# Two matmuls on a tile of ones ahead of each early piece of the second attention

**Profiler page.** The page is one execution under the profiler, slowest core; times in us unless marked ns, Lnnn a source line. Parts: engine busy times, 40 slices in busy tenths (PEclk is TensorE's granted clock), DMA queues, the critical chain, the costliest instruction groups (busy, mean ns, idle before and its releaser), DMA issues.

```text
span 331.2 us, 6251 instructions; the slowest of 8 cores (323.1 to 331.2 us)
## 1 busy us (share of the span) xinstructions
PE 255.1 (77%) x2497; PEld 147.7 (45%) x2497; DVE 194.1 (59%) x449; ACT 166.6 (50%) x280; POOL 24.4 (7%) x58
## 2 busy tenths in 40 slices
PE   7687606999987259656879678778778599999992
PEld 2363404566544235203445423333335346677772
DVE  4872824787811968089675888885740418222246
ACT  2847602556565235004335667778878354443341
POOL 4000040000001700001100000000000000000000
PEclk9899555999999858955555999999999679999997
DMA  6467998022000005770880000000000000000001
GB/s 161 113 202 193 191 141 146 5 66 71 3 3 2 1 0 176 216 178 7 250 251 8 3 3 0 3 2 2 3 3 2 0 0 3 0 2 0 0 2 32
DMA packets 22051, 20.25 MB, mean 61 GB/s; under 512 B 4480, under 2 KB 19008, under 8 KB 22016
## 3 DMA queue, kind: packets, MB, share of 16 engines
q1 hardware_dynamic: 16966, 15.55, 17.5%
q10 hardware_dynamic: 5056, 4.29, 7.1%
HBM read 13.83 MB, written 5.87 MB: 59 GB/s over the span
## 4 chain that ended last, share of the span: by engine, by line
PE 59%; DVE 21%; DMA 9%; ACT 6%; issue 4%; SPq 1%; DVEq 0%; ACTq 0%
DVE Mhalf L1000 10%; PE ps L971 10%; PE ps L1304 9%; PE ps L1328 8%; PE ps L956 5%; PE ps L934 4%; DMA Qst<-MT 4%; PE ps L707 3%; ACT work L1057 3%; PE ps L690 2%; PE ps L662 2%; DMA was<-in_w_assign 2%; PE ps L230 2%; PE ps L702 2%; PE ps L685 2%
## 5 line engine op out<-in xcount | busy, mean ns | idle before, releaser
L1057 ACT ACTIVATE work<-ps 128x512 f32<-128x512 f32 x128 | 69.5, 595 | 49.6 <-PE ps L956 49.0
L1000 DVE TENSOR_REDUCE Mhalf<-ps 128x2 f32<-128x1024 f32 x64 | 75.9, 1222 | 29.2 <-PE ps L934 28.9
L770 ACT ACTIVATE work<-ps 128x512 f32<-128x512 f32 x48 | 27.9, 599 | 33.3 <-PE ps L685 18.9
L731 DVE TENSOR_REDUCE Mneg<-ps 128x4 f32<-128x768 f32 x32 | 30.2, 958 | 23.3 <-PE ps L664 22.5
L934 PE MATMUL ps<-Qst,Q 51*128 51x512 bf16 x128 | 28.6, 469 | 14.2 <-DVE Mhalf L1000 11.2
L971 PE MATMUL ps<-work,Vst 128*32 128x128 f32 (+1 forms) x704 | 38.6, 358 | 0.2 <-ACT work L1057 0.2
L1344 ACT ACTIVATE work<-ps,b1T 128x512 f32<-128x512 f32 x32 | 21.6, 686 | 29.1 <-PE ps L1304 28.4
L956 PE MATMUL ps<-Q,Qst 51*128 51x128 bf16 (+1 forms) x352 | 27.9, 269 | 7.2 <-ACT work L1057 7.1
L1304 PE MATMUL ps<-hT,W 128*128 128x512 f32 x64 | 30.9, 629 | 1.0 <-ACT hT L1259 1.0
L1328 PEld LDWEIGHTS ps<-W,work 128*128 128x128 f32 x256 | 29.7, 192 | 3.3 <-issue 3.1
L1328 PE MATMUL ps<-W,work 128*128 128x128 f32 x256 | 29.7, 275 | 0.0
(11 more groups left out here) (199 smaller groups left out, 296.0 us busy)
## 6 DMA issues: line engine op xcount, KB each, us to landing
W<-in_W SPq DMA_DIRECT2D x1, 2048.0 KB, 10.9
Qst<-k_parts SPq DMA_DIRECT2D x8, 192.0 KB, 3.5
k_parts<-work SPq DMA_DIRECT2D x3, 384.0 KB, 3.4
Qst<-in_c_qrows ACTq DMA_DIRECT2D x1, 1024.0 KB, 18.9
q_parts<-work SPq DMA_DIRECT2D x2, 384.0 KB, 3.3
k_parts<-work SPq DMA_DIRECT2D x3, 256.0 KB, 3.7
Qst<-q_parts SPq DMA_DIRECT2D x4, 192.0 KB, 7.2
Kst<-k_parts SPq DMA_DIRECT2D x4, 192.0 KB, 7.9
```

The source lines that it names most:

```text
L731: dve.tensor_reduce(v.Mneg[s][:, :].rearrange("p (j t) -> p j t", j=J)[:, :, k], banks[:, :, 0:2 * (P + NCL)].rearrange("p a (j n) -> p a ...
L770: act.activation(v.ring[n % RING][:, :], v.ps[:, 4 + n % 2, :], ACT.Exp, scale=SCALE)\
L1000: dve.tensor_reduce(highest, banks, AX.X, ALU.max, negate=True).then_inc(S["slot_free"], 1)
L1057: act.activation(v.ring[n % RING][:, :], v.ps[:, 4 + n % BANKS, :], ACT.Exp, scale=SCALE)\
```

**Starting point.**

| | us |
|---|---|
| time, median of 3 runs | 336.73 (331.41 to 346.89) |
| time of the profiled execution | 333.03 |
| its span, core 1 (slowest) | 331.2, mean granted clock 0.856 |
| span of core 0 | 326.5, mean granted clock 0.880 |
| span of core 2 (shortest) | 323.1, mean granted clock 0.890 |
| PE / DVE / ACT busy, core 1 | 255.1 / 194.1 / 166.6 |

**Task.**

```
h = _layernorm(x, ln1_g, ln1_b)
q, k, v = jnp.split(h @ w_qkv + b_qkv, 3, axis=-1)        # 16 heads of 8
scores = jnp.einsum('bqhd,bkhd->bhqk', q, k) / np.sqrt(DK)
attn = jax.nn.softmax(scores, axis=-1)
o = jnp.einsum('bhqk,bkhd->bqhd', attn, v).reshape(B, S, D)
x = x + o @ w_o + b_o
...
x + moe(_layernorm(x, ln2_g, ln2_b))                      # top 2 of 8 experts
```

**Patch.** Before each of the first 36 uses of a slot, where the use is a piece, TensorE does two matmuls of 128x128 ones by 128x512 ones into the first bank of the slot, after the wait for the slot and before the piece overwrites it.

```diff
@@ def attend2(A, v):
+    WARMING = 36
     LEAD, TURN_LEAD = 6, 3
@@ def tensor(pe): if kind == "piece":
                 if k == 0:
                     pe.wait_ge(v.stacked2[g], loads_of(g))
                 banks = free_slot()
+                if n1 < WARMING:
+                    keep_busy(pe, v, n1 % 2 * 2, 2)
                 t, jp, half = k // 4, k // 2 % 2, k % 2
                 for i in range(2):
                     rows = slice(64 * i, 64 * i + KROWS)
```

**Outcome.** Slower: a run takes 1.4% more time than it did.

The change made the kernel slower: the ratio of after to before is 1.014, 95% interval 1.009 to 1.019. The profiled execution went from 333.03 to 336.1 us. The span of the slowest core went from 331.2 to 334.3 us, and that of core 0 from 326.5 to 333.3 us, although the granted clock went up on every core, from 0.856 to 0.895 before to 0.898 to 0.927 after.

A forecast was written before the change was run, and what follows sets the result against it. The prediction took the second attention's first half as held by VectorE's row maxima and, between them, TensorE. On core 1, minus 5.8 us and plus 1.5 us net minus 4.3: from 333 to 328.5 us, range 323 to 335.

The forecast's parts named there:

- The clock rises near 150 us on every core.: First half of the second attention: the added work closes TensorE's waits; clock up near 150 us instead of 155 to 180.
- At full clock most of the ones matmuls hide in TensorE's waits.: Second attention: VectorE needs 1.22 us a piece, so most of a pair's 0.45 us at full clock hides in TensorE's waits.
- What a pair costs by itself.: A pair of 512-column matmuls on TensorE, estimated at 0.85 us at half clock and 0.45 at full.
- The early pieces at half clock and the first pair cost 1.5 us.: Core 1 before 150 us: dearer pieces at half clock, the first one fully on the path, plus 1.5 us.
- The clock is worth 5.8 us on the slowest core.: Core 1 after 150 us: about 17 pieces at 1.42 us instead of 1.76, minus 5.8 us.
- Cores whose clock had risen early by themselves: Cores that rose early were expected to gain only about 1 us, while the slowest core sets the time.
- The strongest way to the other side: Clock stays low or TensorE becomes the limit: some 10 us slower, 343 us; slower by over 2% had chance 0.09.

**Why the prediction was wrong.**

The main cause: the two ones matmuls before a piece take 0.54 us of a TensorE that has little time left there, and lengthen each piece by 0.30 to 0.32 us even at full clock; the earlier rise of the clock that they bring gives back less than they cost. It was shown where the clock had nothing to give: with the same pairs before 28 later pieces, at a granted clock of 1.00 with and without them, those pieces took 53.3 instead of 44.4 us on every core, and the kernel became 1.028 times as long (1.015 to 1.042).

- *The clock rises near 150 us on every core.* Right in the main. It was back at 1.00 at 144 to 147 us, against 156 to 181 us before. On four cores it fell again, on two of them until 156 and 157 us, and one of these was the slowest. The Trainium skill, "TensorE: Matmul & The Clock Gate", Part 1, describes a gate whose default state is the low clock and which activity opens; the trace agrees, with 0.50 in the low state and 1.00 in the other, and with the rise after 5 us in which TensorE was busy for 4.46.
- *At full clock most of the ones matmuls hide in TensorE's waits.* This is the step that failed. The prediction set a pair's 0.45 us against VectorE's 1.22 us for a maximum, as if TensorE waited at every piece, and took 1.42 us for a piece with its ones. It took 1.83 (29.2 us for 16). No row shows 1.42, and it was too low even without ones: over maxima 20 to 28 at full clock a piece takes 1.56 us without them (12.5 us for 8) and 1.86 with them (14.9 us for 8). TensorE works in order, and beside the pieces it has fills and value matmuls (0.22 and 1.01 us in the chain) to do. Over these eight pieces it was busy for 9.4 of 12.5 us without ones and for 13.3 of 14.9 us with them. The seven pairs among them take 3.8 us and the stretch grew by 2.4 us, so of their cost less than two fifths hid, not most.
- *What a pair costs by itself.* A little low: 0.85 us at half clock and 0.45 at full were estimated. In the chain a pair that follows other work takes 0.96 and 0.54 us up to the start of the piece. The Trainium skill, "TensorE: Matmul & The Clock Gate", Part 1, states 426.7 ns from start to start of 512-column matmuls at half clock and 215.7 ns at full, by which a pair would be 0.85 and 0.43 us, an estimate. In long rows of ones matmuls elsewhere in the kernel before the trace has the same, 427 and 216 ns; what a pair takes beyond that lies mostly between its second matmul and the piece, 0.31 us from start to start at full clock.
- *The early pieces at half clock and the first pair cost 1.5 us.* Mis-sized. The first pair took 1.0 us, and twelve maxima took 17.3 to 19.5 instead of 15.8 us, so it was 2.5 to 4.7 us; the upper end is that of the two cores whose clock fell again for 6.8 us. VectorE set the pace there before, with 1.24 us for a maximum; at half clock a pair and its piece take TensorE 1.50 us. No row shows the 1.5 us of the forecast. Ones before the first 10 pieces alone left the kernel at 334.0 and 334.9 us against 331.3.
- *The clock is worth 5.8 us on the slowest core.* Most of the gross value was there, but it was spent. With ones before the first 10 pieces only, the core that did best took 26.2 us from the start of row maximum 12 to that of 28, where the slowest core before took 31.0: 4.8 us, though its clock was not full all the time. With the ones in place the same core gains 1.7 us. Cores whose clock had risen early by themselves were forecast to gain 1 us and lost: core 0 took 6.8 us more.
- *The strongest way to the other side*, a TensorE that becomes the limit, was named with 343 us, as something that happens at the low clock. It happened at the full clock too, and milder: 336.1 us.

What stays open: how much of the ones' cost would go if they stood ahead of the wait for the slot. By the trace it is at most 2.6 to 4.2 us in 31, an estimate. And what makes the clock fall again on some cores and not on others is not shown.

**What to carry to other kernels.**

Work that only keeps the clock up is free where TensorE waits for something that doesn't depend on it, as before the attention (12 more ones matmuls there changed nothing that could be measured, nor did they keep the clock up in it); between pieces that another engine waits for it is paid. Before adding it, follow TensorE's order from one hand-over to the next and add it there: TensorE was idle for a quarter of the time (3.0 of 12.5 us over eight pieces), which looked like room for most of 3.8 us of ones, and 1.4 us of them hid. And compare with a core that had the full clock sooner by itself: from its first maximum on, the attention took 112.4 us on the best core before and 116.9 us on the slowest, so the clock that was to be won there was worth some 4.5 us.

**What the runs showed of the hardware.**

A granted clock of 0.50 can last while TensorE's records look full: on core 1 before, it was 4.44 of 5 us busy at 175 us and stayed at 0.50 until 181 us. Such records include the way through the array. With pairs of long ones matmuls added, core 1 was busy for 4.89 and core 4 for 4.46 of the 5 us from 140 us, and they had the full clock at 144.4 and 146.6 us. That the records of many small matmuls overstate the work is a reading that no run here tests. And the eight cores of one execution, with one program and equal work, got it back at times from 156 to 181 us, which spread the attention, from its first maximum on, from 112.4 to 116.9 us; with ones before every early piece the spread was smaller, 116.7 to 118.9 us, and lay at the slow end.
